# Another order of GpSimd's work in the first stage of a two-layer kernel, and two divisions on ScalarE

### What is the reference?

```python
# layer 0: weight and delta are 1024 x 1024, scale has one value per row and group of 128 columns
lora_delta = lora_B @ lora_A * (LORA_ALPHA / LORA_RANK)
cb = codebook / jnp.clip(jnp.max(jnp.abs(codebook)), 1e-08)
scale = jnp.exp(scale_log)
wg = (weight + lora_delta).reshape(O, I // GROUP, GROUP)
normalized = wg / scale
thresholds = (cb[:-1] + cb[1:]) * 0.5
idx = jnp.searchsorted(thresholds, normalized, side='left')
quantized = cb[idx]
w = jax.lax.stop_gradient(quantized - normalized) + normalized
w_eff = (w * scale).reshape(O, I) + lora_delta
x = x + x @ w_eff.T
# layer 1: W, and for each of the 8 batches a low-rank pair A[adapter], B[adapter] of rank 16
x = x + x @ W + (x @ A[adapter]) @ B[adapter]
```

### What was edited?

- GpSimd takes the low parts of step `p - 2` ahead of the division of step `p + 1`, behind the addition and the fold.
- The divisions of steps 8 and 12 go from GpSimd (one instruction) to ScalarE (four).
- GpSimd's six pieces for the last stage stood at `p` = 7, 8, 10, 11, 12 and 13; five stand at 9, 10, 11, 12 and 13, and the sixth behind the low parts of step 15. ScalarE's high part of the first `t1` block moves from 8 to 10.
- TensorE makes the delta of step 13 between the two tiles of step 8, and not ahead of step 8.

```diff
-        NORM_BY_A = (9, 13, 15)
+        NORM_BY_A = (8, 9, 12, 13, 15)
...
             def normalise(k):
                 wsum_wait(pool, k)
-                if k in FOLDED:
-                    fold(k)
                 if k in NORM_BY_A:
...
             for p in range(6, STEPS):
                 if p + 1 < STEPS:
                     weigh(p + 1)
+                    wsum_wait(pool, p + 1)
+                    fold(p + 1)
+
+                low_weff(p - 2)
+                if p + 1 < STEPS:
                     normalise(p + 1)
-                low_weff(p - 2)
                 if p in (6, 7):
                     low(W[p - 2])
 
-                if p in (7, 11):
-                    sum_t1(p // NJ - 1)
-                if p in (8, 12):
-                    low_b11(p // NJ - 2)
-                if p in (10, 13):
-                    low_t1(p // 13)
+                if p in (9, 11):
+                    sum_t1(p // 11)
+                if p in (10, 12):
+                    low_b11(p // 12)
+                if p == 13:
+                    low_t1(0)
...
             low_weff(LAST)
+            low_t1(1)
...
-                oldest = m // NJ - 2 if m >= 8 and m % NJ == 0 and m < 18 else None
...
-                if oldest is not None and oldest < 2:
-                    high_t1(oldest)
+                if m in (10, 12):
+                    high_t1(m // 12)
...
+            BETWEEN = {4: 8, 5: 10, 8: 13}
+
             def accumulate(k):
...
-                    if t and k in (4, 5):
-
-                        delta_product(2 * k)
+                    if t and k in BETWEEN:
+
+                        delta_product(BETWEEN[k])
...
             for k in range(4, STEPS):
-                if k > 4 and (k == 5 or k + 5 < STEPS):
+                if k == 5 or k in (6, 7, 9, 10):
                     delta_product(k + 5 if k > 5 else 9)
```

### Where does the old version spend its time?

How to read it: one execution, slowest core, us unless ns; L and a number is a source line. 1 busy time by engine, 2 the same in 40 slices (tenths; PEclk the granted TensorE clock), 3 DMA queues, 4 the chain that set the end, 5 groups by cost and what they waited for, 6 DMA issues and landing times.

```text
span 314.2 us, 4526 instructions
## 1 busy us (share of the span) xinstructions
PE 294.9 (94%) x1382; PEld 240.1 (76%) x1382; DVE 249.9 (80%) x415; ACT 172.3 (55%) x280; POOL 118.1 (38%) x106
## 2 busy tenths in 40 slices
PE   1399999998799999999999999999999999999996
PEld 1365567787688878888888888888888888888885
DVE  5899999999999889989996956938838649559341
ACT  3898988799899598586142413403505324234100
POOL 0899999999999967332000000000000000000000
PEclk9999999999999999999999999999999999999999
DMA  6983111101114000044018092290460640821202
GB/s 177 369 296 124 37 34 44 33 27 43 33 37 164 4 0 2 0 134 136 0 67 268 2 289 46 75 259 0 134 200 0 197 137 0 286 48 49 85 35 101
DMA packets 13475, 31.17 MB, mean 99 GB/s; under 512 B 2322, under 2 KB 7954, under 8 KB 12434
## 3 DMA queue, kind: packets, MB, share of 16 engines
q1 hardware_dynamic: 13458, 30.98, 31.4%
HBM read 22.58 MB, written 8.39 MB: 99 GB/s over the span
## 4 chain that ended last, share of the span: by engine, by line
PE 63%; POOL 24%; SPq 6%; issue 4%; DMA 2%; DVE 0%; POOLq 0%
PE acc L1553 11%; PE acc L1551 11%; PE acc L1552 11%; PE q_ps L1551 5%; PE q_ps L1552 5%; PE q_ps L1553 5%; PE ps_u L1538 5%; POOL norm L541 5%; POOL w_lo L524 5%; POOL weff_lo L568 4%; PE acc L1398 3%; POOL delta L547 3%; PE acc L1406 2%; POOL norm L559 2%; PE acc L1557 2%
## 5 line engine op out<-in xcount | busy, mean ns | idle before, releaser
L1033 DVE SCALAR_TENSOR_TENSOR q_ps<-mask,dcb,q_ps 128x512 f32<-128x512 uint8 x96 | 72.0, 750 | 5.1 <-ACT mask L696 2.3
L696 ACT ACTIVATE mask<-norm,negbrk 128x512 uint8<-128x512 f32 x96 | 62.5, 719 | 1.2 <-DVE norm L1015 0.7
L1398 PE MATMUL acc<-w_hi,weff_hi 128*128 128x512 f32 x96 | 37.6, 392 | 0.6 <-issue 0.6
L1398 PE MATMUL acc<-w_lo,weff_hi 128*128 128x512 f32 x96 | 37.5, 390 | 0.0
L1406 PE MATMUL acc<-w_hi,weff_lo 128*128 128x512 f32 x104 | 26.1, 393 | 1.4 <-POOL weff_lo L568 1.4
L877 ACT ACTIVATE p_hl<-ps_u 128x256 fp32r<-128x256 f32 x8 | 3.1, 382 | 44.2 <-PE ps_u L1538 44.2
L843 ACT ACTIVATE s_hi<-s_whole 128x1024 fp32r<-128x1024 f32 x8 | 8.5, 1062 | 32.5 <-DVE s_whole L1165 32.5
L1551 PE MATMUL acc<-t_hi,s_hi 128*128 128x512 f32 x64 | 24.9, 389 | 0.0
L1552 PE MATMUL acc<-t_lo,s_hi 128*128 128x512 f32 x64 | 24.9, 389 | 0.0
L1553 PE MATMUL acc<-t_hi,s_lo 128*128 128x512 f32 x64 | 24.9, 389 | 0.0
L1367 PE MATMUL ps_d<-a_hi,b_hl 128*128 128x256 f32 x32 | 11.7, 383 | 12.5 <-DVE a_lo L949 6.2
(11 more groups left out here) (184 smaller groups left out, 806.1 us busy)
## 6 DMA issues: line engine op xcount, KB each, us to landing
x_raw<-xT SPq DMA_DIRECT2D x8, 1024.0 KB, 5.9
y_out<-y SPq DMA_DIRECT2D x14, 512.0 KB, 3.2
stage<-w SPq DMA_DIRECT2D x8, 512.0 KB, 7.4
b_raw<-lora_b SPq DMA_DIRECT2D x64, 64.0 KB, 3.7
wraw<-weight SPq DMA_DIRECT2D x14, 256.0 KB, 2.8
y_out<-y SPq DMA_DIRECT2D x3, 256.0 KB, 2.0
stage<-weight SPq DMA_DIRECT2D x2, 256.0 KB, 7.1
stage<-lora_a SPq DMA_DIRECT2D x8, 64.0 KB, 4.3
```

The costliest lines, as they stand in the source:

```text
L696: a.activation(mask[:, k % 2, i, :], norm[:, k % NN, :], ACT.Sign, bias=negbrk[:, i + 1:i + 2]).then_inc(mask_ready, 1)
L1033: v.scalar_tensor_tensor(out=bank, in0=mask[:, k % 2, n - 1, :], scalar=dcb[:, n:n + 1], in1=bank, op0=ALU.mult, op1=ALU.add).then_inc(sel ...
L1398: t_.matmul(acc[2 * i + h][:], weff_hi[:, k % 3, t, i * P:(i + 1) * P], w[:, j * OP + t, h * HB:(h + 1) * HB], start=j == 0 and n == 0 and ...
```

### What were the times without the change?

| what | value |
|---|---|
| time, median of 3 runs | 315.93 us (315.42 to 316.02) |
| the profiled execution's own time | 315.97 us |
| its span | 314.2 us |
| TensorE matmuls busy | 294.9 us (94%) |
| VectorE busy | 249.9 us (80%) |
| ScalarE busy | 172.3 us (55%) |
| GpSimd busy | 118.1 us (38%) |

### What was predicted before the run?

TensorE's waits of 3.3 us in steps 6 to 12, mostly for GpSimd's low parts, were the ceiling; after new waits it keeps about 2.1 us, giving 313.9 us, range 312.8 to 315.3 us.

### What happened to the run time?

The edit hardly moved the run time (-0.43%).

The changed kernel took 314.42 us (median of 5 runs, 314.28 to 314.76), the kernel before 315.93 us (5 runs in the same comparison, 315.42 to 316.13). The ratio is 0.9957 with a 95% interval of 0.9943 to 0.9972, so the change makes the kernel 1.5 us faster (0.9 to 1.8 us by the interval). The profiled span went from 314.2 to 312.6 us.

What follows compares the result with a forecast made beforehand.

Steps and rivals of the forecast that it cites:

- The ceiling is TensorE's waits, 3.3 us: Steps 6 to 12, first stage: TensorE loses 0.82, 1.38, 0.55 and 0.52 us, the most the end can come earlier.
- The new waits: TensorE, first stage: waits for low parts of about 0.6 us at step 9 and 1.0 us at step 12.
- In step 8: TensorE, first stage: ahead of the kernel before by about 3 us at this step.
- GpSimd loses 4.5 us of work: Ahead of step 12's low parts: two divisions of 1.04 us and one piece of 2.40 us come off GpSimd.
- waits about 2.5 us more: GpSimd by step 7: new idle time, as low parts asked for ahead of the division wait for ScalarE's high parts.
- step 12's low parts come 2.0 us earlier: GpSimd, first stage: low parts come 2.0 us earlier, not 4.5, because of the new idle time.
- ScalarE's two divisions add 1.27 us each: ScalarE, first stage: 1.27 us more work in each of two steps.
- the norms of step 13: VectorE's input: comes 0.7 us late, which VectorE can absorb.
- its wait of 2.04 us in step 14: VectorE: this wait goes, since the banks it hangs on drain earlier.
- The sixth piece: GpSimd's work for the last stage: ends some 5 us before that stage asks for it.

### Why the prediction came out as it did

The prediction was 313.9 us with a range of 312.8 to 315.3 us; the kernel took 314.42 us, from 315.93. The direction held, the range held, and the gain was 1.5 us where 2.0 was forecast. That the number came so near is in part luck, as several terms of the sum missed in opposite directions.

**The main cause.** TensorE had almost no idle time from 83 us to the end; before that and in step 12 of the first stage it waited for low parts of the weight that GpSimd makes, and GpSimd was busy without a gap. What counts is GpSimd's work and idle time ahead of those low parts. With the divisions of steps 8 and 12 alone moved to ScalarE, the kernel took 314.72 us against 315.76 beside it, 1.04 us of the gain. With the pieces, and what was moved with them (ScalarE's high part and TensorE's delta product of step 13), in their new places as well, but the divisions still ahead of the low parts, it took 313.68 us, 1.04 us less again. Putting the low parts ahead of the divisions, the last part of the change, made it 314.42 us: this part costs 0.6 to 0.7 us as the change stands, and 1.1 us (314.18 against 313.10 us) with GpSimd's sixth piece out of VectorE's way. The 314.18 us have a spread of 1.2 us, but the two traces say the same, 1.0 us from step 5 to the last stage.

**The ceiling is TensorE's waits, 3.3 us, of which it keeps 2.1 us.** The last stage's first matmul started at 133.76 us and not at 135.86: 2.10 us. The new waits that were forecast as 0.6 us in step 9 and 1.0 us in step 12 were 0.55 and 0.98 us. But 3.3 us less these two gives 1.7 us, so the 2.1 us didn't follow from the terms given for TensorE. In step 8 it was 3.6 us ahead and not 3: the same matmul began at 82.89 us and at 86.53 us before. Of that, 0.55 us is an early wait in step 4, which stands in the profile of the kernel before and not in that of the changed one. The change didn't remove it: it is back in a kernel that differs from the changed one only in the division of step 12. Counted from a point behind it, a short wait of TensorE in step 5, the stretch up to the last stage is 1.55 us shorter than before. So the traces give 1.5 to 2.1 us for the first stage, and how often the early wait comes stays open.

**GpSimd loses 4.5 us of work and waits about 2.5 us more, so step 12's low parts come 2.0 us earlier.** The low parts came 2.1 us earlier, but two terms missed and cancelled in part: the waits behind ScalarE's high parts were 1.05 and 1.90 us, 3.0 us and not 2.5, and the sum left out the diagonal of step 15, 0.9 us of work that the change put behind these low parts. With the divisions ahead of the low parts again, the second gap was filled by the division and the diagonal of step 10, and the low parts of step 12 came another 0.64 us earlier. The prediction counted these waits but didn't ask whether the order that made them brought anything.

**ScalarE's two divisions add 1.27 us each and make the norms of step 13 come 0.7 us late for VectorE.** The second half didn't come. The norms were not late: VectorE began step 13 at 99.76 us, 6.56 us behind step 12, its usual pace, and its wait of 2.04 us in step 14 fell to 0.23 us. ScalarE's extra work cost TensorE one wait of 0.20 us, in step 6, which was gone with the division of step 8 back on GpSimd. With the division of step 12 back on GpSimd the kernel took 315.39 us, 0.97 us more; with that of step 8 back 314.20 us, no more, as GpSimd had an idle microsecond in front of it.

**The sixth piece ends some 5 us before the last stage asks for it.** This is the step that cost time. As a deadline for TensorE it is right: the piece ended at 129.2 us and the stage began at 133.76 us. But the sum took the piece as free, and it ran beside VectorE. VectorE's sum `s4` of two blocks of the first batch's tokens, which took 0.68 us, took 2.90 us, and the piece itself 3.38 us where it had taken 2.40. VectorE had no idle time from there to 166 us, and in the second batch TensorE came upon sums that VectorE hadn't finished. The span from the last stage's first matmul to the end was 178.8 us; it had been 178.3. With the piece moved to an idle place of GpSimd ahead of step 14's low parts, the sum took 0.68 us and the stretch 178.3 us again; with that and the divisions ahead of the low parts the kernel took 313.10 us, where it took 313.68 us with the divisions first alone. This term of 0.5 us, put at nothing, is as large as the gap between the forecast gain and the measured one; since the other terms missed as well, the match is no proof that it alone makes the gap.

The GPSIMD Engine Reference of the Trainium skill, in its section on key points, says that GpSimd shares its SBUF interfaces with VectorE, which contends with it in instructions that have two SBUF inputs. The trace agrees: the block sum has two such inputs and was stretched from 0.68 to 2.90 us, while VectorE's mask sums, with one input in PSUM, took 0.75 us beside a busy GpSimd throughout the first stage.

What stays open: which of the pieces' new places and the earlier delta product of step 13 brings how much of the second 1.04 us. They were not run apart. In the run with the two divisions alone the wait for that product was 0.55 us, and the wait for step 7's low parts 1.21 us.

### What carries over to other kernels?

When an engine without idle time makes what the bottleneck waits for, count both its work and its idle time ahead of that point: a task taken off is worth its full length only where no wait stands between it and the point, as the two equal divisions show (1.0 us and nothing). Asking for an input earlier in a queue makes the queue wait for it; leave in front of it whatever work can fill the wait. Before a piece is called free because its deadline is far, look at which other engine works at that time and on what memory, and whether that engine has idle time to give.

### What did the runs show of the hardware?

An fp32 TENSOR_TENSOR of VectorE with two inputs in SBUF, 128x512, took 0.68 us alone and 2.90 us when a GpSimd TENSOR_TENSOR of 128x1024 ran beside it; that one took 3.38 us in place of 2.40. By their ends the three instructions involved ran one after the other: the piece began at 125.80 us, while VectorE's `x_lo` (two SBUF inputs, 128x1024) was running, and ended 2.3 us behind the end of `x_lo` (126.91 us), about its own length; the sum began at 126.84 us and ended 0.56 us behind the end of the piece (129.18 us), about its own length too. So a short instruction can be held for the rest of a long one of the other engine, and the stretch depends on when it starts; the factor of four is no rate. In all four kernels with the piece behind step 15 the sum took 2.90 us, and in the four others 0.68 us.
